# Two graph layers in three rounded products, three expert-weight buffers, and moved edge batches and weight parts

**Profile.** One profiled execution on the slowest core, in us unless ns is written; L12 is line 12 of the kernel. 1 busy time (PEld: TensorE's weight loads), 2 busy tenths in 40 slices (PEclk: granted clock), 3 DMA queues, 4 the chain that ended last, 5 costly groups with the idle time before them and its releaser, 6 DMA issues.

```text
span 4373.6 us, 57164 instructions
## 1 busy us (share of the span) xinstructions
PE 3237.3 (74%) x17284; PEld 2631.4 (60%) x17285; DVE 2148.4 (49%) x5088; ACT 1068.8 (24%) x1873; POOL 1408.8 (32%) x931
## 2 busy tenths in 40 slices
PE   2555560003998994299781999999999999999598
PEld 2444450001444442189670998898898899899555
DVE  7999980410233236166454554545545545544423
ACT  0000000210000001033231444444444444444132
POOL 1577777667677777523523000000000000000000
PEclk9999995556999997599895999999999999999689
DMA  9744544864555553344513433333334333333010
GB/s 400 230 111 110 111 87 82 286 189 108 138 130 131 134 114 39 130 116 132 148 41 116 154 126 116 124 125 126 112 126 136 112 125 117 115 122 105 33 31 20
DMA packets 380150, 547.80 MB, mean 125 GB/s; under 512 B 127283, under 2 KB 282842, under 8 KB 375994
## 3 DMA queue, kind: packets, MB, share of 16 engines
q1 hardware_dynamic: 246196, 473.67, 31.6%
q0 software_dynamic: 126432, 47.51, 9.8%
q10 hardware_dynamic: 7462, 25.89, 1.7%
HBM read 398.99 MB, written 147.99 MB: 125 GB/s over the span
## 4 chain that ended last, share of the span: by engine, by line
PE 62%; POOL 13%; DVE 9%; issue 7%; DMA 6%; ACT 1%; DVEq 1%; SPq 0%; ACTq 0%; POOLq 0%; PEldq 0%
PE bank L624 42%; PE bank L578 12%; POOL plane_a L454 10%; DMA plane_a<-pair,slot 3%; DVE eq L1135 2%; PE bank L803 2%; PE bank L797 1%; POOL slots_x L476 1%; DMA erow<-in_L_ffn_b 1%; PE bank L564 1%; PE bank L640 1%; DVE hit_hi L1140 1%; PE bank L707 1%; DVE own L1137 1%; POOL yg L506 1%
## 5 line engine op out<-in xcount | busy, mean ns | idle before, releaser
L578 PE MATMUL bank<-ring,nat 128*128 128x512 f32 (+1 forms) x1400 | 546.7, 551 | 315.3 <-DMA ring<-plane_a 289.0
L454 POOL DMA_INDIRECT plane_a<-pair,slot x392 | 642.3, 1638 | 384.9 <-issue 135.1
L454 POOL DMA_INDIRECT plane_w<-pair,slot x392 | 634.5, 1619 | 335.8 <-issue 121.5
L624 PE MATMUL bank<-ring_hi,h_hi 128*128 128x448 f32 x1750 | 658.5, 376 | 2.4 <-DVE ring_lo L1378 2.4
L1378 DVE TENSOR_TENSOR ring_lo<-ring_lo,ring_hi 128x448 fp32r<-128x448 f32 x875 | 525.0, 621 | 251.1 <-ACT ring_hi L955 250.2
L624 PE MATMUL bank<-ring_lo,h_hi 128*128 128x448 f32 x1750 | 647.3, 370 | 0.0
L624 PE MATMUL bank<-ring_hi,h_lo 128*128 128x448 f32 x1750 | 646.5, 369 | 0.0
L578 PEld LDWEIGHTS bank<-ring,nat 128*128 128x128 f32 x1400 | 251.2, 191 | 605.3 <-issue 589.6
L955 ACT ACTIVATE ring_hi<-ring_lo 128x448 fp32r<-128x448 f32 x875 | 497.0, 576 | 401.8 <-PE bank L624 383.9
L532 PE MATMUL bank<-parts,eq 128*128 (+1 forms) x3136 | 132.3, 170 | 319.9 <-DVE hit_hi L1140 319.7
L624 PEld LDWEIGHTS bank<-ring_hi,h_hi 128*128 128x128 f32 x1750 | 332.7, 190 | 32.4 <-DVE ring_lo L1378 4.3
(11 more groups left out here) (277 smaller groups left out, 5000.0 us busy)
## 6 DMA issues: line engine op xcount, KB each, us to landing
ring_lo<-plane_w SPq DMA_DIRECT2D x175, 1120.0 KB, 5.4
ring<-plane_a SPq DMA_DIRECT2D x60, 1280.0 KB, 5.9
plane_a<-nat SPq DMA_DIRECT2D x25, 1600.0 KB, 45.0
plane_w<-nat SPq DMA_DIRECT2D x100, 400.0 KB
w_hl<-w_split POOLq DMA_DIRECT2D x14, 2048.0 KB, 12.4
keyrow<-key_rows ACTq DMA_DIRECT2D x49, 512.0 KB, 4.2
part_in<-in_L_ffn_W SPq DMA_DIRECT2D x16, 1024.0 KB, 11.3
w_split<-part_hi SPq DMA_DIRECT2D x16, 1024.0 KB, 6.7
```

The lines of the kernel that those rows point to most:

```text
L454: g_.indirect_dma_start(out=plane, out_offset=bass.IndirectOffsetOnAxis(slot[:, t:t + 1], 0), in_=pair[:, k, t:t + 1], in_offset=None, com ...
L578: last = mm(agg_ps[f][:, 0:width], hs[:, t, f * 128:(f + 1) * 128], ring[:, t, 0:width], start=(t == 0), stop=(t == NT - 1))
L624: last = mm(ps, lhs[x], rhs[y], start=start and n == 0, stop=stop and n == 2)
```

**Old kernel.**

| What | us or share |
|---|---|
| median of 3 runs | 4377.71 |
| profiled execution, its time | 4375.39 |
| its span | 4373.6 |
| TensorE matmul busy | 3237.3 (74%) |
| VectorE busy | 2148.4 (49%) |
| ScalarE busy | 1068.8 (24%) |
| GpSimd busy | 1408.8 (32%) |
| one ScalarE rounding of a 128x448 tile, gated layers (L955) | 576 ns |
| one VectorE remainder of a 128x448 tile, gated layers (L1378) | 621 ns |
| first edge batches of `plane_a` to first graph matmul | up to 1058 |
| graph convolutions, first to last matmul | 1058 to 1665 |
| experts | 1854 to 2283 |
| gated layers | 2395 to 4075 |

**Task.**

```python
# two graph convolutions, N = 3125, D = 256
norm = dis[row] * ew * dis[col]
for W, b, g, be in ((W1, b1, ln_g1, ln_b1), (W2, b2, ln_g2, ln_b2)):
    h_res = h
    xw = h @ W
    h = segment_sum(norm[:, None] * xw[row], col, num_segments=N) + (dis * dis)[:, None] * xw + b
    h = safe(relu(safe(layernorm(safe(h), g, be)))) + h_res
# experts, E = 8, H = 1024, top 2 of softmax(xt @ Wr + br)
y = gelu(xe @ W1[e] + b1[e]) @ W2[e] + b2[e]
out = sum of the two chosen experts' y, weighted
# gated graph layers
for i in range(5):
    agg = segment_sum((h @ weight[i])[src] * edge_attr[:, None], dst)
    h = gru_cell(agg, h, w_ih, w_hh, b_ih, b_hh)
```

**Change tried.** It does five things. The graph convolutions take three products of rounded parts each, with the splits of the plane's tiles done on ScalarE and VectorE at places set by TensorE's position (rings of 7 rounded tiles and 15 tiles of the plane), chunk widths of 512, 384 and 256, and two sets of sums. The finishing work of a chunk is spread over the row tiles of the next. The expert weights get three buffers instead of two, with a single semaphore that counts their loads. The weight parts are stored one per batch of `plane_a` from batch 30 on, and four zero fills go with a batch instead of three. Of the batches of `plane_w` 31 instead of 39 come before the experts, and 18 instead of 10 between the experts' loads.

```diff
-W1 = 39
+W1 = 31
+BP, P0 = 30, 4
+WB = 3
+GWID = [512] * 5 + [384, 256]
+RS, RH = 15, 7
+RP = RS // RB
+MID = 3
+RL = RH - 1
...
             for n in range(FW * NT):
-                sp.wait_ge(scat_a, 16 * G * (n // 3 + 1))
+                sp.wait_ge(scat_a, 16 * G * (n // FW + 1))
...
             load_part(0)
-            load_part(1)
             for n in range(PARTS):
...
+                sp.wait_ge(scat_a, 16 * G * (BP + n))
                 sp.wait_ge(part_l, n + 1)
...
-                if n + 2 < PARTS:
-                    load_part(n + 2)
+                if n + 1 < PARTS:
+                    load_part(n + 1)
...
+            for q in range(2 * GCH):
+                c = q % GCH
+                for r in range(NT // RB):
+                    n = NT // RB * q + r
+                    if n >= RP:
+                        sp.wait_ge(used, RB * (n - RP + 1))
+                    sp.dma_start(gring_lo[:, RB * (n % RP):RB * (n % RP + 1), 0:GWID[c]].bitcast(FP32),
+                                 adj_a[RB * r * 128:RB * (r + 1) * 128, GOFF[c]:GOFF[c] + GWID[c]].rearrange("(b p) d -> p b d", p=128)).then_inc(ring_in[n % RP], 16)
...
+            def load_expert(e):
+                b = 2 * e % WB
+                if e > 0:
+                    pool.wait_ge(w_in, 64 * e)
...
+            load_expert(0)
+            load_expert(1)
...
-            for e in range(1, X0):
-                b = e % 2
-                if e >= 2:
+            for e in range(2, X0):
+                if e >= WB:
-                    done = pool.value_load(first_i[0:1, e - 1:e], min_val=1, max_val=ST)
+                    done = pool.value_load(first_i[0:1, e - 2:e - 1], min_val=1, max_val=ST)
                     pool.wait_ge(y_rdy, done + 1)
...
-                for n in range(W1 + (NB - W1) * (e - 1) // (X0 - 1), W1 + (NB - W1) * e // (X0 - 1)):
+                load_expert(e)
+                for n in range(W1 + (NB - W1) * (e - 2) // (X0 - 2), W1 + (NB - W1) * (e - 1) // (X0 - 2)):
                     scatter_w(n)
...
+            for q in range(2 * GCH):
+                l, c = divmod(q, GCH)
+                if q >= 2:
+                    pe.wait_ge(aggT_rdy, q - 1)
+                for t in range(NT):
+                    n = NT * q + t
+                    if n == 0:
+                        pe.wait_ge(hs_ready, 1)
+                    if q == GCH and t * 128 in GOFF:
+                        pe.wait_ge(chunk_done[0], GOFF.index(t * 128) + 1)
+                    pe.wait_ge(ring_l, n + 1)
+                    w_ = GWID[c]
+                    for f in range(KD):
+                        at = slice(f * 128, (f + 1) * 128)
+                        last = product(sum_ps[q % 2][f][:, 0:w_], (hs_hi[l][:, t, at], hs_lo[l][:, t, at]),
+                                       (gring_hi[:, n % RH, 0:w_], gring_lo[:, n % RS, 0:w_]), t == 0, t == NT - 1)
+                    last.then_inc(used, 1)
+                    if t == MID and q > 0:
+                        project(q - 1)
+            project(2 * GCH - 1)
...
+            def high_a(n):
+                if n % RB == 0:
+                    p = n // RB
+                    act.wait_ge(ring_in[p % RP], 16 * (p // RP) + 16)
+                if n >= RH:
+                    act.wait_ge(used, n - RH + 1)
+                w_ = GWID[n // NT % GCH]
+                A(gring_hi[:, n % RH, 0:w_], gring_lo[:, n % RS, 0:w_].bitcast(FP32), ACT.Copy).then_inc(ring_h, 1)
...
+            def low_a(n):
+                w_ = GWID[n // NT % GCH]
+                v.wait_ge(ring_h, n + 1)
+                V.tensor_tensor(gring_lo[:, n % RS, 0:w_], gring_lo[:, n % RS, 0:w_].bitcast(FP32), gring_hi[:, n % RH, 0:w_].bitcast(FP32), ALU.subtract).then_inc(ring_l, 1)
...
+            for q in range(2 * GCH):
+                for t in range(NT):
+                    n = NT * q + t + RL
+                    if n < 2 * GCH * NT:
+                        low_a(n)
+                    if q > 0:
+                        if t == MID + 1:
+                            take_conv(q - 1)
+                        if t == MID + 3:
+                            keep_finite(q - 1)
+                        if t == MID + 6:
+                            spread(q - 1)
+                        if t == MID + 9:
+                            normalize(q - 1)
+                        if t == MID + 12:
+                            add_to_res(q - 1)
+                        if t == MID + 15 and q <= GCH:
+                            scale_again(q - 1)
```

More of the change, by code:

```diff
@@ L36 @@
 RB = 5
+GWID = [512] * 5 + [384, 256]
+GCH = len(GWID)
+GOFF = [sum(GWID[:c]) for c in range(GCH)]
+RS, RH = 15, 7
+RP = RS // RB
+MID = 3
+RL = RH - 1
 FW = 4
@@ L47 @@
 PARTS = 2 * X0
-MOE_WORDS = 4 * WW + 2 * (H0 + D) + 4 * D + 10 * 128 + 2 * H0 + D + 4 * H0 + 10 * D + 64
+MOE_WORDS = 6 * WW + 3 * (H0 + D) + 8 * 128 + 4 * H0 + 64
 ST = 2 * NT + X0 - 1
@@ L116, in build @@
         mean = sb("mean", [128, NT]); var = sb("var", [128, NT]); std = sb("std", [128, NT]); rstd = sb("rstd", [128, NT])
+        slot = sb("slot", [EP, ET], U32); pair = sb("pair", [EP, 2, ET])
+        scope.append(ExitStack())
+        hs0_lo = sb("hs0_lo", [128, NT, D], FP32R)
+        under_res = sb("under_res", [128, NT, D])
+        gw = sb("gw", [128, 2, KD, D]); under_front = sb("under_front", [128, 2 * WW - NT * D - 4 * D])
+        hs0_hi = sb("hs0_hi", [128, NT, D], FP32R); hs1_hi = sb("hs1_hi", [128, NT, D], FP32R); hs1_lo = sb("hs1_lo", [128, NT, D], FP32R)
+        gring_lo = sb("gring_lo", [128, RS, 512], FP32R); gring_hi = sb("gring_hi", [128, RH, 512], FP32R)
+        aggT = sb("aggT", [128, KD, 512])
+        grow = sb("grow", [128, 2, 3, D])
+        conv = sb("conv", [128, 4, D]); fin_mask = sb("fin_mask", [128, 4, D], U32); safe = sb("safe", [128, 4, D])
+        hs_hi, hs_lo = (hs0_hi, hs1_hi), (hs0_lo, hs1_lo)
+        scope.pop().close()
         xT = sb("xT", [128, KD, NP])
-        slot = sb("slot", [EP, ET], U32); pair = sb("pair", [EP, 2, ET])
         scope.append(ExitStack())
@@ L182, in build, with within @@
         scope.append(ExitStack())
-        w_hl = sb("w_hl", [128, 2, 2, WW], FP32R)
-        erow = sb("erow", [128, 2, H0 + D])
-        xtile = sb("xtile", [128, 3, D]); xe = sb("xe", [128, KD, 128])
+        w_hl = sb("w_hl", [128, WB, 2, WW], FP32R)
+        erow = sb("erow", [128, WB, H0 + D])
         xe_hi = sb("xe_hi", [128, 2, KD, 128], FP32R); xe_lo = sb("xe_lo", [128, 2, KD, 128], FP32R)
-        hb = sb("hb", [128, H0]); hg = sb("hg", [128, H0]); ytile = sb("ytile", [128, 2, D])
         hT_hi = sb("hT_hi", [128, 2, H0 // 128, 128], FP32R); hT_lo = sb("hT_lo", [128, 2, H0 // 128, 128], FP32R)
-        yg = sb("yg", [128, 4, 2, D]); acc = sb("acc", [128, 2, D])
+        cells, taken = xT[:, :, :].rearrange("p k n -> p (k n)"), [0]
+        def within(n):
+            taken[0] += n
+            return cells[:, taken[0] - n:taken[0]]
+        xtile = within(3 * D).rearrange("p (b f) -> p b f", b=3); xe = within(KD * 128).rearrange("p (k n) -> p k n", k=KD)
+        hb = within(H0); hg = within(H0); ytile = within(2 * D).rearrange("p (b f) -> p b f", b=2)
+        yg = within(8 * D).rearrange("p (b k f) -> p b k f", b=4, k=2); acc = within(2 * D).rearrange("p (b f) -> p b f", b=2)
         scope.pop().close()
@@ L228, in build @@
         hs_ready = sem("hs_ready"); chunk_done = [sem(f"chunk_done{l}") for l in range(2)]
[L229 to L233, removed]
+        ring_in = [sem(f"ring_in{r}") for r in range(RP)]
+        ring_h = sem("ring_h"); ring_l = sem("ring_l"); used = sem("used")
+        aggT_rdy = sem("aggT_rdy"); projd = sem("projd"); conv_taken = sem("conv_taken"); cvar = sem("cvar"); cstd = sem("cstd")
         nat_ready = sem("nat_ready"); nat2_ready = sem("nat2_ready"); tr_done = sem("tr_done"); tr_out = sem("tr_out"); logits_done = sem("logits_done")
         moe_in = sem("moe_in"); lmax = sem("lmax"); lexp = sem("lexp"); counted = sem("counted"); ranked = sem("ranked"); xs_zeroed = sem("xs_zeroed"); slots_ready = sem("slots_ready"); x_sorted = sem("x_sorted")
-        raw0_in = sem("raw0_in"); bias0_in = sem("bias0_in"); raw_in = sem("raw_in"); bias_in = sem("bias_in"); part_got = [sem(f"part_got{b}") for b in range(2)]; part_h = sem("part_h"); part_l = sem("part_l"); part_kept = [sem(f"part_kept{b}") for b in range(2)]; w_ready = sem("w_ready")
+        w_in = sem("w_in"); part_got = [sem(f"part_got{b}") for b in range(2)]; part_h = sem("part_h"); part_l = sem("part_l"); part_kept = [sem(f"part_kept{b}") for b in range(2)];
         xt_in = [sem(f"xt_in{b}") for b in range(3)]; x_turned = sem("x_turned"); xe_rdy = sem("xe_rdy"); h_ps = sem("h_ps"); hb_rdy = sem("hb_rdy"); hg_rdy = sem("hg_rdy")
@@ L301, in _ @@
             load_part(0)
-            load_part(1)
             for n in range(PARTS):
+                if n == P0:
+                    for i in range(LAYERS):
+                        sp.wait_ge(v_out, 4 * i + 4)
```

(235 more changed lines are left out.)

47 lines of the change are left out of this document (10 added, 37 removed).

**Estimate beforehand.** Bounds: GpSimd's edge batches before the graph layers, TensorE in them and the expert loop, weight loads between experts. 4378 - 118 - 25 - 25 = 4210 us; predicted 4205 us, between 4160 and 4255; faster 0.96.

**Outcome.** Faster: a run takes 3.5% less time than it did.

The changed kernel takes 4222.75 us (4219.34 to 4226.48, 4 runs) beside 4376.48 us of the kernel before in the same session: a ratio of 0.9651, with a 95% interval of 0.9637 to 0.9665, or 154 us less. The profiled execution took 4222.63 us.

The account below looks back on a forecast made before the run.

Parts of the forecast that it names:

- The price of a product: Graph layers: 0.859 us per full float32 product, 0.685 us for three split ones; a 50-product chunk from about 42.9 to 34.3 us.
- The graph layers: Both layers take about 480 us against 607, the 19 us hole between them goes; allowing some waits, 118 us saved.
- The loss that was feared: Graph layers: VectorE's some 17 us of finishing work per chunk stands in line with TensorE; 55 us a chunk, 4460 us total.
- The edge batches: Before the graph layers: one weight part after each batch's start uses time when GpSimd only issues; 25 us saved.
- the forecast's slow ones: Eight edge batches of 22.3 us while weight parts stream, against 16.7 us without; together they cost about 45 us.
- The experts: Expert loop: three buffers start weight loads earlier, against three waits of 14 to 15 us; expert 7 still waits; 25 us saved.

**Why the prediction was right, and which of its terms were not.**

The main cause is shown: the kernel is 154 us faster because the graph layers became 136 us shorter, and 100 us of that is the product format. With one full float32 product put back into the otherwise unchanged new kernel, the time rose from 4222.75 to 4313.5 us and the graph stage from 490.7 to 590.5 us.

- **The price of a product was right.** The forecast took 0.859 us for a full float32 product of 512 columns, from the graph layers before, and 0.228 us for a split one, from the experts before, and so 34.3 instead of 42.9 us a chunk. In the timeline of TensorE after the change, split matmuls of 512 columns start 0.227 us apart; the full ones, put back, take 42.92 us for 50.

```profile
1060.34 0.63 PE L566 MATMUL bank<-gring_lo,hs_hi 128*128 128x512 f32 x1
1060.76 0.63 PE L566 MATMUL bank<-gring_hi,hs_lo 128*128 128x512 f32 x1
...
1069.20 0.39 PE L566 MATMUL bank<-gring_lo,hs_hi 128*128 128x512 f32 x1
1069.42 0.39 PE L566 MATMUL bank<-gring_hi,hs_lo 128*128 128x512 f32 x1
1069.65 0.39 PE L566 MATMUL bank<-gring_hi,hs_hi 128*128 128x512 f32 x1
```

  The Trainium skill, page "FP8 and Floating Point Precision", section "TensorE Precision Notes", says that true FP32 is four passes through the array, the products of the high and low parts with each other. The trace agrees nearly: 0.858 / 0.227 is 3.8 split products to a full one. Three products leave out that of the two low parts. The first two rows stand 0.42 us apart, at the lower of the clock's two levels: TensorE had stood idle for 289 us, with a granted clock of 0.50 in the scatter's last 105 us; it was 0.52 from 1056 to 1062 us, and 1.00 from there to 1066.

- **The graph layers gained more than forecast, 136 us instead of 118.** Their new length was forecast well: about 480 us and some 9 us for waits of TensorE, against 490.7 us measured up to the add. Their old length was read too short: 607 us, up to 1665 us, which is only where the chain leaves TensorE. The last graph matmul of the kernel before ended at 1674 us, and VectorE's finishing of the last chunks, which had fallen behind, lasted until the add at 1685, 20 us beyond the forecast's end. The new order alone, with the old product format, is worth 36.6 us. The loss that was feared, VectorE's finishing work standing in line with TensorE, did not come: VectorE is busy with splits for 208.9 us in these layers (350 of them), but in all TensorE waited 5.3 us for it after the first tile, as the list of waits says (us in total, times, longest; the longest, 289.3 us, is the one before the stage).

```profile
PE bank L566 <- DVE gring_lo L1216: 294.6, 8, 289.3
```

- **The edge batches gave nothing instead of 25 us; this step failed.** It took for granted that storing one weight part per batch would put each at the batch's start. The first four were there, but the fifth left at 810.90 us, when its batch had begun at 759: ScalarE and VectorE prepared the graph's nodes in between. From then on the parts followed each other on their own cycle of load, rounding and store, 15.3 us, across batches of 17 to 30 us, and so into the batches' ends. SyncE's timeline shows it:

```profile
740.27 0.36 SPq L324 DMA_DIRECT2D w_split<-part_hi  x1
...
810.90 0.37 SPq L324 DMA_DIRECT2D w_split<-part_hi  x1
...
826.41 0.36 SPq L324 DMA_DIRECT2D w_split<-part_hi  x1
...
841.74 0.36 SPq L324 DMA_DIRECT2D w_split<-part_hi  x1
```

  From 686.9 to 981.8 us 15 batches took 44 us more than 15 quiet ones; before, the parts had cost 42 us. The last batch of the first plane began at 1032.4 us, 3.2 us later than before (first transfer of that batch, before and after):

```profile
1029.19 1.54 POOL L454 DMA_INDIRECT plane_a<-pair,slot  x1 [2.20 <-DMA plane_a<-pair,slot]
```

```profile
1032.36 1.55 POOL L459 DMA_INDIRECT plane_a<-pair,slot  x1 [2.20 <-DMA plane_a<-pair,slot]
```

  That the first graph matmul still came 2.5 us earlier has another cause. Before, SyncE loaded the graph layers' weights between the last landing and the first panel, which it asked for 4.4 us behind that landing (1049.43 us in the chain); after, it had loaded them at 987 us and asked for the panel at once, at 1048.44 us.

  Preparing the nodes ahead of all parts brought later parts to the starts of their batches, and there a batch cost 18.3 us on average and not the 22.3 of the forecast's slow ones; but the time of 4218.15 us is not distinct from 4222.75, as the first parts again ran on a cycle of their own. That well placed parts would give the whole 25 us is not shown: by an estimate from these batches, 1.5 us for each of 16 parts, some 24 us of the 42 us would stay. The wait that an ill-placed part lengthens is the one for the batch's last landing. The Trainium skill, page "DMA: Bandwidth & Descriptors", section "Anatomy of one DMA — SWDGE (gpsimd) path", puts most of a transfer's fixed 2 us down to the receipt of the last byte, longest when the target is HBM. The trace agrees on the size in quiet batches, where GpSimd waits 2.2 us, and shows up to 7.8 us with parts on the way.

- **Not foreseen: GpSimd came onto the path.** The forecast left the routing's length alone; it grew by 16.7 us. VectorE had the routing ready 133 us earlier than before, but GpSimd ended its batches only 115 us earlier, although eight of them were moved away. The 31 that stayed took 19.2 us each, the 39 before 18.3. The panels of the graph layers were read faster beside them (172 GB/s moved between the first and the last graph matmul, against 136 before); with the full product put back, at 143 GB/s, a batch took 18.4 us. That the panels slow the batches is argued from these numbers; no run tested it by itself. Behind the batches GpSimd now also issued the loads of the first two experts, with a wait of 13.62 us between them, and so the first row left 10.7 us after the routing was ready. With one batch fewer ahead of the experts the kernel took 4212.36 us (ratio to the kernel before 0.9610, 0.9594 to 0.9626). Another 4 us of the 16.7 is TensorE's: in this profile it ran the router's transposes and product at a granted clock of 0.50, against 0.66 before. The other 2 us were not traced.

- **The experts gained 24 us, as forecast (25).** The forecast spoke of three loads at the end of waits of 14 to 15 us; they are these on the chain before, and the one of 13.80 us at 2157.74.

```profile
2073.00 14.51 DMA erow<-in_L_ffn_b
...
2121.09 15.58 DMA erow<-in_L_ffn_b
```

  One is left after, for the last expert, as forecast, and TensorE's waits for weights fell from 27.8 to 8.2 us. With the wait of two buffers and the same 18 batches between the loads, TensorE stood for 51.1 us and the kernel took 4273.33 us, so the third buffer is what makes room for the batches. What it gives with the 10 batches of before was not measured.

So the total came within 18 us of the forecast of 4205 us in part because errors met: 18 us too little for the graph layers and 6 us in the rest that were not counted (and not traced; the runs of the kernel before lie 10 us apart), against 22 us too much for the way to the first graph matmul and 17 us not seen in the routing. The forecast's own terms add up to 4210 us; the last 5 us it took off without a reason.

**What to carry to other kernels.**

Price a change of product format from another stretch of the same trace that already uses it: that term held to a few per cent. When a stage shrinks, look at what ran beside it: an engine that was done 27 us early became the last to finish. A wait that only keeps work from starting too early does not place it; whether a transfer hits the quiet part of a batch depends on whether its own chain is ready in time.

**What the runs showed of the hardware.**

A batch of eight element-wise scatters took 16.7 us with no weight parts on the way. Beside the loads and stores of parts the wait at its end for the last landing grew from 2.2 to as much as 8.1 us in the trace of the kernel before and 7.8 in that of the changed one; where the store fell on the batch's start the wait stayed near 2.2 us, and the issue of the last transfer took 2.7 to 3.1 us instead of 1.56. GpSimd's stream of scatters also has single gaps of 5 to 6.5 us before an issue, for which the trace shows no releaser; one fell into the same batch, near 823 us, in the traces of before and after, and the changed kernel had another at 923 us. What causes them stays open.
